# A root moved from GpSimd to VectorE before the first attention stream, and the last products of a two-layer block woven into score maxima

**Trace summary.** One profiled execution on the slowest core, in us unless ns is written; L12 is line 12 of the kernel. 1 busy time (PEld: TensorE's weight loads), 2 busy tenths in 40 slices (PEclk: granted clock), 3 DMA queues, 4 the chain that ended last, 5 costly groups with the idle time before them and its releaser, 6 DMA issues.

```text
span 1183.9 us, 18816 instructions
## 1 busy us (share of the span) xinstructions
PE 1016.2 (86%) x6667; PEld 676.7 (57%) x6669; DVE 698.9 (59%) x1430; ACT 525.0 (44%) x883; POOL 338.3 (29%) x647
## 2 busy tenths in 40 slices
PE   7499999999999687888988899974637978999998
PEld 4478888888887333333456558662314434657566
DVE  5864445445446378677565442685795755773753
ACT  3332222222243577665545541434663643554643
POOL 5133443433431646434343200333223100000000
PEclk9599999999999779988999989976677988999999
DMA  6301121121350000000000200020000000000000
GB/s 146 65 23 45 40 50 43 41 52 40 115 174 1 1 2 3 2 2 3 2 3 3 104 23 1 1 54 1 2 2 2 3 2 0 1 10 1 9 10 9
DMA packets 63068, 32.26 MB, mean 27 GB/s; under 512 B 47697, under 2 KB 61665, under 8 KB 62737
## 3 DMA queue, kind: packets, MB, share of 16 engines
q1 hardware_dynamic: 62992, 31.27, 10.0%
HBM read 29.81 MB, written 1.05 MB: 26 GB/s over the span
## 4 chain that ended last, share of the span: by engine, by line
PE 68%; DVE 16%; issue 4%; ACT 4%; POOL 3%; DMA 0%; POOLq 0%; DVEq 0%; ACTq 0%
PE bank L803 17%; PE bank L829 8%; PE bank L938 4%; PE bank L1227 3%; PE bank L1421 3%; PE bank L1156 3%; PE bank L1053 3%; PE bank L1021 2%; PE bank L983 2%; PE bank L1207 2%; DVE mx L2428 2%; PE bank L1260 1%; DVE mxc L2428 1%; PE bank L1037 1%; PE bank L1243 1%
## 5 line engine op out<-in xcount | busy, mean ns | idle before, releaser
L2428 DVE TENSOR_REDUCE mx<-bank 128x2 f32<-128x512 f32 (+1 forms) x176 | 117.9, 689 | 73.7 <-PE bank L1156 37.6
L1831 ACT ACTIVATE prob<-bank 128x512 f32<-128x512 f32 x176 | 103.0, 597 | 82.3 <-PE bank L1207 55.1
L1599 ACT ACTIVATE hhi<-hh 128x512 fp32r<-128x512 f32 x72 | 45.6, 634 | 156.4 <-DVE hh L2266 144.0
L2262 DVE TENSOR_TENSOR hu<-bank,sg 128x512 f32<-128x512 f32 x64 | 44.3, 692 | 92.7 <-PE bank L803 92.7
L803 PE MATMUL bank<-xh,wh 128*128 128x512 f32 x288 | 91.3, 398 | 0.3 <-DVE hh L2266 0.3
L803 PE MATMUL bank<-xlo,wh 128*128 128x512 f32 x288 | 90.8, 397 | 0.0
L803 PE MATMUL bank<-xh,wl 128*128 128x512 f32 x288 | 90.7, 396 | 0.0
L2254 DVE TENSOR_TENSOR hlo<-hh,hhi 128x512 fp32r<-128x512 f32 x72 | 57.1, 794 | 50.4 <-ACT hhi L1599 50.4
L2873 POOL TENSOR_TENSOR wl<-wraw,wh 128x512 fp32r<-128x512 f32 x72 | 81.2, 1128 | 13.0 <-POOL wh L2870 13.0
L2841 POOL TENSOR_TENSOR rs<-ve,power 128x4 f32<-128x4 f32 x16 | 19.6, 1228 | 213.6 <-DVE ve L2308 74.5
L1677 ACT ACTIVATE sg<-bank 128x512 f32<-128x512 f32 x72 | 43.2, 600 | 64.2 <-PE bank L803 64.2
(11 more groups left out here) (456 smaller groups left out, 2260.6 us busy)
## 6 DMA issues: line engine op xcount, KB each, us to landing
wraw<-in_L_ffn_wg_dram SPq DMA_DIRECT2D x64, 64.0 KB, 2.3
wraw<-in_L_ffn_wu_dram SPq DMA_DIRECT2D x64, 64.0 KB, 2.4
wraw<-in_L_ffn_wd_dram SPq DMA_DIRECT2D x32, 128.0 KB, 2.4
l_raw<-in_L_ffn_w_dram SPq DMA_DIRECT2D x2, 1024.0 KB, 7.2
mun<-in_L_ffn_mu_dram SPq DMA_DIRECT2D x1, 2048.0 KB, 7.7
xs<-in_x_dram SPq DMA_DIRECT2D x2, 512.0 KB, 4.4
w1s<-in_L_ffn_W_dram SPq DMA_DIRECT2D x2, 512.0 KB, 8.1
stage<-in_L_ffn_W_in_base_dram SPq DMA_DIRECT2D x1, 1024.0 KB, 8.2
```

The lines of the kernel that those rows point to most:

```text
L1599: return act.activation(dst, src, ACT.Copy, scale=scale)
L1831: act.activation(t.prob[k][:, :], bank[3 + n % 2][:, :], ACT.Exp).then_inc(S("probs"), 1)
L2262: tt(hu[k % 2][:, :], bank[4 + (n + 1) % 4][:, :], sg[k % 2][:, :], ALU.mult).then_inc(once("up_used"), 1)
L2428: V.reduce_max(out_, bank[n % 3][:, :].rearrange("p (h t) -> p h t", h=heads), AX, negate=True)\
```

**Starting point.**

| what | before |
|---|---|
| time, median of three (us) | 1189.42 |
| the profiled execution: time / span (us) | 1185.68 / 1183.9 |
| granted TensorE clock, mean of the span | 0.915 of full |
| busy: PE / DVE / ACT / POOL (us) | 1016.2 / 698.9 / 525.0 / 338.3 |
| granted clock from 385 to 444 us, from 829 to 917 us (slices of the page) | 0.7 and 0.7; 0.6, 0.7, 0.7 |
| VectorE's chain for one small tile of four columns, from one operation's start to the next (us) | 0.16 to 0.25 |
| VectorE's waits for the four last products (us) | 3.37, 0.76, 0.88, 0.76 |
| VectorE's copy of turned queries that stands beside the maxima, at 890.17 us (us) | 0.68 |
| the eight maxima of the third group on VectorE | 885.38 us, 4.88 us long |

**Task.**

```python
def _L2_ffn_ref(x, w1, b1, ln_g, ln_b, w2, b2):      # x: 4 x 256 x 256, w1: 1024 x 256, w2: 256 x 1024
    h = jax.nn.silu(bitlinear158(x, w1, b1))         # rms norm, rounding to 8 bits, ternary weights
    h = jax.nn.gelu(h, approximate=False)
    h = layer_norm(h, ln_g, ln_b)
    return bitlinear158(h, w2, b2)                   # the "last products" are of this line
...
x = x + jnp.tanh(g_ffn[0]) * _L0_ffn_ref(...)        # a mixture of 64 experts
x = x + jnp.tanh(g_xattn[1]) * _L1_xattn_ref(_layernorm(x, axis=-1), ctx_512, ctx_512)   # stream A
...
x = x + jnp.tanh(g_ffn[2]) * _L2_ffn_ref(_layernorm(x, axis=-1), ...)
x = x + jnp.tanh(g_xattn[3]) * _L3_xattn_ref(_layernorm(x, axis=-1), ctx_512, ctx_512, ...)   # stream C
```

**Patch.** Two things. For the eight tiles ahead of stream A, the root is computed by VectorE in nine dependent small operations (`rsqrt`), and GpSimd's `root` there is taken out of its program. In stream C the third group's eight score tiles and the four turnings and products of the block's second half are interleaved on TensorE, and the maxima and additions likewise on VectorE; the products' banks become 3 and 4 in turn (they were 0, 1 and 2), each with new waits, the last maximum goes between the question for the root and the wait for it, and GpSimd's root stands in front of the third group's split of maxima. The copy of turned queries on VectorE, which stood between the maxima and the additions, is now behind both.

```diff
--- before.py
+++ after.py
@@ -163,7 +163,7 @@
 
 
 L2_BANKS = ((4, 5, 6), (3, 4, 5))
-L2_LATE_BANKS = ((4, 5, 6), (0, 1, 2))
+L2_LATE_BANKS = ((4, 5, 6), (3, 4))
 Q2T_USE, DOWN_USE = (9, 10, 12, 14), (11, 13, 15, 16)
 L2_FREED = ([("q1T", 1)] + [("l2_pre", n + 1) for n in range(8)] +
             [("q2T", 1), ("q2T", 2), ("l2_rows", 1), ("q2T", 3), ("l2_rows", 2), ("q2T", 4), ("l2_rows", 3), ("l2_rows", 4)])
@@ -503,7 +503,10 @@
 
         def of_l2(h, n):
 
-            b = (L2_BANKS if n < Q2T_USE[0] else L2_LATE_BANKS)[h][n % 3]
+            if h == 1 and n >= Q2T_USE[0]:
+                b = L2_LATE_BANKS[1][(n - Q2T_USE[0]) % 2]
+            else:
+                b = (L2_BANKS if n < Q2T_USE[0] else L2_LATE_BANKS)[h][n % 3]
             return bank[b], bankb[b]
 
         def l2_rows_of(h, i):
@@ -1129,8 +1132,6 @@
                             has_left(("k", s, 1))
                     if n >= 3:
                         pe.wait_ge(S("maxed"), n - 2)
-                    if stream == "C" and n == 24:
-                        pe.wait_ge(S("l2_rows"), 2 * T0)
                     if L == "l1f":
                         i = 0 if k < 2 else 1
                         if i == 0:
@@ -1174,6 +1175,8 @@
                     to = bank[3 + n % 2]
                     if stream == "C" and n == 0:
                         pe.wait_ge(S("l2_pre"), 16)
+                    if stream == "C" and n in (16, 17):
+                        pe.wait_ge(S("l2_rows"), T0 + n - 13)
                     if stream == "A" and n == 0:
                         pe.wait_ge(once("prepared"), 1)
                         pe.wait_ge(once("prep_done"), len(PREP + PREPB))
@@ -1344,8 +1347,22 @@
                         for s in here("by_query"):
                             if stream == "C" and s == 2:
                                 if k == 7:
-                                    for n in range(8):
-                                        by_query(s, n)
+                                    by_query(s, 0)
+                                    by_query(s, 1)
+                                    by_query(s, 2)
+                                    turn_hidden(1, 0)
+                                    turn_hidden(1, 1)
+                                    by_query(s, 3)
+                                    l2_down(1, 0)
+                                    turn_hidden(1, 2)
+                                    by_query(s, 4)
+                                    l2_down(1, 1)
+                                    turn_hidden(1, 3)
+                                    by_query(s, 5)
+                                    l2_down(1, 2)
+                                    by_query(s, 6)
+                                    l2_down(1, 3)
+                                    by_query(s, 7)
                             elif k < tiles_of(groups[s][0]):
                                 by_query(s, k)
                         if stream == "A":
@@ -1356,8 +1373,6 @@
                                 turn_inputs(1)
                                 for i in range(T0):
                                     l2_up(1, i)
-                            if (sl, k) == (1, 7):
-                                l2_last(1)
                             if (sl, k) == X_TURNED_AT:
                                 turn_x(0)
                             if (sl, k) in LOGITS_AT:
@@ -1469,8 +1484,14 @@
 
             def l2_free(h, n):
 
-                if h == 1 and Q2T_USE[0] <= n < Q2T_USE[0] + 3:
-                    pe.wait_ge(S("maxed"), 24)
+                if h == 1 and n in Q2T_USE[0:2]:
+                    pe.wait_ge(S("probs"), 15 + Q2T_USE.index(n))
+                elif h == 1 and n in Q2T_USE[2:4]:
+                    pe.wait_ge(S("q2T"), T0 + Q2T_USE.index(n))
+                elif h == 1 and n in DOWN_USE[1:3]:
+                    pe.wait_ge(S("l2_rows"), T0 + DOWN_USE.index(n))
+                elif h == 1 and n in DOWN_USE:
+                    pe.wait_ge(S("q2T"), T0 + DOWN_USE.index(n) + 1)
                 elif n >= 3:
                     name, count = L2_FREED[n - 3]
                     pe.wait_ge(S(name), h * L2_TOTAL[name] + count)
@@ -2114,13 +2135,20 @@
                 return [stt(out=out_(i), in0=src(i), scalar=mv[:, i, 0:1], in1=w, op0=ALU.subtract, op1=ALU.mult)
                         for i in range(tiles)]
 
-            def stats_of(step, scale, tiles):
+            def stats_of(step, scale, tiles, beside=None):
 
                 step(*[V.bn_stats(bn[:, i, :], xs[:, i, :]) for i in tiles])
                 step(*[V.bn_aggr(mvx[:, i, :], bn[:, i, :]) for i in tiles])
                 t = slice(tiles[0], tiles[-1] + 1)
-                ask(ts(vex[:, t], mvx[:, t, 1], scale ** -2, 1e-5 * scale ** -2, ALU.mult, ALU.add))
-                root_made()
+                var = ts(vex[:, t], mvx[:, t, 1], scale ** -2, 1e-5 * scale ** -2, ALU.mult, ALU.add)
+                if len(tiles) > T0:
+                    step(var)
+                    rsqrt(step, rsx[:, t], vex[:, t])
+                else:
+                    ask(var)
+                    if beside:
+                        beside()
+                    root_made()
                 step(stt(out=nmx[:, t], in0=mvx[:, t, 0], scalar=-1.0, in1=rsx[:, t], op0=ALU.mult, op1=ALU.mult))
 
             def three_parts(step, parts, v, left):
@@ -2502,8 +2530,16 @@
                         for s in here("by_query"):
                             if stream == "C" and s == 2:
                                 if k == 7:
-                                    for n in range(8):
-                                        max_of(s, n)
+                                    max_of(s, 0)
+                                    max_of(s, 1)
+                                    max_of(s, 2)
+                                    dve.wait_ge(S("l2_bias"), 2)
+                                    for i in range(T0):
+                                        max_of(s, 3 + i)
+                                        l2_add_row(1, i)
+                                    dve.wait_ge(S("l2_rows"), 2 * T0)
+                                    stats_of(step, 0.25, range(T0, 2 * T0), lambda: max_of(s, 7))
+                                    dve.sem_inc(S("ln_x"), 1)
                             elif k < tiles_of(groups[s][0]):
                                 max_of(s, k)
                         if k == 4:
@@ -2550,10 +2586,6 @@
                                 l2_norm2(1)
                                 l2_shift(1)
                                 l2_round_hidden(1)
-                            if (sl, k) == (1, 7):
-                                l2_add(1)
-                                stats_of(step, 0.25, range(T0, 2 * T0))
-                                dve.sem_inc(S("ln_x"), 1)
                             if (sl, k) == (7, 5):
                                 norm_tokens(step, 0)
                             if (sl, k) in LOGITS_MAX_AT:
@@ -2715,14 +2747,18 @@
                     ts(h2[:, i, :], h2[:, i, :], l2v[:, 52 + i:53 + i], ROUND, ALU.mult, ALU.add).then_inc(S("l2_r2"), 1)
                 step(ts(l2v[:, 48:52], l2v[:, 48:52], gates[:, 6:7], None, ALU.mult))
 
+            def l2_add_row(h, i):
+
+                row = l2_rows_of(h, i)
+                dve.wait_ge(S("l2_down"), T0 * h + i + 1)
+                stt(out=row, in0=of_l2(h, DOWN_USE[i])[0][:, 0:D], scalar=l2v[:, 48 + i:49 + i], in1=row,
+                    op0=ALU.mult, op1=ALU.add).then_inc(S("l2_rows"), 1)
+
             def l2_add(h):
 
                 dve.wait_ge(S("l2_bias"), h + 1)
                 for i in tiles:
-                    row = l2_rows_of(h, i)
-                    dve.wait_ge(S("l2_down"), T0 * h + i + 1)
-                    stt(out=row, in0=of_l2(h, DOWN_USE[i])[0][:, 0:D], scalar=l2v[:, 48 + i:49 + i], in1=row,
-                        op0=ALU.mult, op1=ALU.add).then_inc(S("l2_rows"), 1)
+                    l2_add_row(h, i)
                 dve.wait_ge(S("l2_rows"), T0 * (h + 1))
 
             for f in range(F1 // P):
@@ -2892,7 +2928,6 @@
                 split(E // 2 // SLOTN, k, shared=True)
             end_loop(3, [n for n in STAGES[2] if n])
             step = Steps(pool, S("pool_step_b"))
-            root(rsx[:, :], vex[:, :])
             step(G.memset(qst[:, :, :], 0.0))
             step(G.memset(kstx[:, :, :, :], 1.0))
             for t_, d in ((vstx, 9), (vstf, 17)):
@@ -3011,10 +3046,10 @@
                 keys(0)
                 for sl in range(-4, S_ + (1 if stream == "A" else 2)):
                     here = lambda what: standing_there(stream, what, sl)
+                    if stream == "C" and sl == 2:
+                        root(rsx[:, T0:2 * T0], vex[:, T0:2 * T0])
                     for s in here("maxima"):
                         max_parts(s)
-                    if stream == "C" and sl == 2:
-                        root(rsx[:, T0:2 * T0], vex[:, T0:2 * T0])
                     for s in here("parts"):
```

**After the run.**

| what | before | after |
|---|---|---|
| time, median (us) | 1189.93 (1187.84 to 1190.53, 4 executions) | 1174.07 (1168.30 to 1174.41, 4 executions) |
| profiled execution: time / span (us) | 1185.68 / 1183.9 | 1174.17 / 1172.4 |
| granted TensorE clock, mean of the span | 0.915 | 0.923 |

A forecast was written before the change was run, and what follows sets the result against it. It took two chains that nothing else covers, with TensorE idle in each, as the bound: ahead of stream A and in stream C. 7.5 + 3 = 10.5 us less gave 1178.5 us, range 1173.5 to 1183.5.

The forecast's parts named there:

- 7.5 us in front of stream A: Ahead of stream A: GpSimd's clearing and first keys run in its idle time, so queries start earlier; 7.5 us counted.
- 3 us in stream C: Stream C, second half: weaving brings the statistics and nmx about 3 us earlier, and the remaining groups with them.
- VectorE's nine small operations: Root ahead of stream A: nine operations of about 0.21 us take 1.9 us, as long as GpSimd's way; nothing lost.
- 7.8 us there: Stream A's first queries: start at about 393.5 for 401.33, all on the path since every group hangs on the first.
- one or two us more: Both stretches: less idle time ahead may lift TensorE's clock and give this, or another engine may partly eat the gain.
- a start some 4 us earlier: Stream C's last products: quantised rows are ready from 883 to 886.4, so the woven chain starts some 4 us earlier.
- 1 us given back: Woven chain in stream C: five score tiles between its parts and two banks instead of three cost about 1 us.
- granted clock at 0.7 in both stretches: TensorE ahead of stream A and in stream C: clock taken as 0.7; less idle ahead may lift it.
- strongest case for the other side: Woven order delays third group's scores beyond the chain's gain, stream A's clock falls longer: 1191 us; slower given 0.02.

The follow-up runs named there:

- the woven kernel whose clearing comes later: The change with the root ahead of stream A given back to GpSimd, so only stream C's products are woven: 1182.34 us, ratio 0.9946 against the kernel before.

**Why the prediction was right.**

Forecast was 1178.5 us, between 1173.5 and 1183.5, by 7.5 us in front of stream A plus 3 us in stream C. Measured were 1174.07 us, 15.9 us less than before. The direction and both mechanisms were right, both sizes too small, and the range held the median by 0.6 us only (one of its four executions, at 1168.30 us, lies below the range). By marks inside the traces, the change takes 9.9 us ahead of and in stream A and 6.4 us in and behind stream C.

The main cause: GpSimd's program had the root in front of 10.3 us of clearing and first keys that need nothing of it, and GpSimd took them up only behind the root. It sat idle for 23.04 us, then did all of it while TensorE waited 8.95 us. With the root gone from its place the clearing ran in the idle time, and TensorE had the first turned queries 13.1 us behind the first addition of the experts' result, in place of 21.0 us.

- In front of stream A the prediction held that VectorE's nine small operations are as long as the way over GpSimd, and that the order of the work is what is gained. Right. With the root still made by GpSimd but behind the clearing and the keys, the first queries came after 13.12 us, with VectorE's root after 13.13 us. With VectorE's root and GpSimd made to wait, they came after 21.36 us and the kernel took 1186.71 us, ratio 0.9995 (0.9970 to 1.0020).
- It read 7.8 us there, all on the path, and counted 7.5. It was 7.9 us at the first queries. Of the 2 us more in this stretch 1.5 had come by the first exponential: behind a shorter idle stretch of TensorE the granted clock was at half (1.2 GHz) for 20.5 us in place of 30.7 us. I had named the clock as worth "one or two us more" and left it out of the sum. That such a gain lasts is not certain: with the idle stretch of the kernel before filled with products that nothing reads, the first exponential came 2.3 us sooner, and some 80 us on all of it was gone. The Trainium skill ("TensorE: Matmul & The Clock Gate", Part 1) says of the clock that the throttled state is the default and that activity releases it; its table of states has 1.2 and 2.4 GHz. The records of all traces agree on the two levels, with 0.50 and 1.00 and nothing else.
- For the woven chain it forecast a start some 4 us earlier, with 1 us given back. The difference was about right, its terms weren't. The first turning starts 7.0 us earlier, since TensorE had been free and waited only for ScalarE's first quantised rows, and 3.3 us are given back to the score tiles between the parts. The last addition comes 3.8 us earlier, and so does nmx, the last number of the layer norm behind it (3.77 us).
- Its 3 us in stream C is the term that was most mis-sized: 6.4 us were measured, in every trace with the weave but one (383.3 to 383.5 us from the first half's rounding to the end, for 389.7 to 389.9). I stopped counting at nmx. The lead was 4.74 us at the 25th exponential of stream C and 3.65 us at VectorE's copy `rbc` (194.27 us behind that rounding before, 190.62 after). The other 2.7 us come in the next 10 us of the kernel before: from `rbc` to the fourth column maximum `cmx` it took 10.51 us, and 7.80 us after. There the clock is low in the kernel before and not in the kernel after:

```profile
989.20:996.00 6.80, 5.65 (x19) 4.15 (x18) 3.38 (x9) 1.10 (x2) 0.00 (x0) 0.50 0.00 0
977.70:984.50 6.80, 4.31 (x25) 3.40 (x26) 3.59 (x11) 0.98 (x2) 0.00 (x0) 1.00 0.00 0
```

- So far as the traces tell, the weave itself gives some 3.7 us, near the forecast, and 2.7 us are luck in where a low stretch falls. None of the traces with the weave has it, but neither have the three traces in the old order in which nmx came 2.0 us late, and they take 7.8 us there as well. With the last maximum put back in front of the statistics, nmx came 0.7 us later and the end 3.2 us, with a low stretch of 10.2 us in place of 3.4 us in work that kept TensorE over 92% busy. Why the low stretches come where they do was not settled. What the order of the products, their two banks and the moved copy give each was not measured.
- The prediction had TensorE's granted clock at 0.7 in both stretches and hoped that less idle time ahead might lift it. In the woven stretch it hardly did: the first eight products took 1.86 us, the last 1.03. Filling the idle time ahead with products that nothing reads left nmx at the same 103.91 us behind the first half's rounding, but the first products were still slow, so the clock's price for them was not measured. In the old order a price shows, though not at the end: in a trace of the root on VectorE alone two of the four groups of products took 1.89 us, nmx came 109.70 us behind that rounding, for 107.68, and the end 389.91 us behind it, for 389.72.
- Its strongest case for the other side was that the woven order holds up the third group's scores. The score tiles did cost the chain 3.3 us, less than it gained, and no execution of the kernel after took more than 1174.41 us, where that case has 1191.

The median difference (15.9 us) and the sum of the two stretches (16.3 us) agree, although the first pair of spans differs by 11.5 us only: the traced execution of the kernel after had lost 4.8 us ahead of both changed places. The agreement to half a microsecond is in part chance, since the kernel before alone varies by 3.9 us in the first of the two stretches.

**What to carry to other kernels.**

Ask of every engine that waits long in front of a stage what stands behind the wait in its program and needs nothing of it; moving such work in front of the wait took 7.9 us off, whichever engine then did the waited-for operation. When a chain of small hand-overs between three engines stands behind a block of independent work, weave the two, and put on the tail only what the next stage needs. For a change of 1%, compare marks inside the traces and not spans: two executions of one kernel differed here by 5.0 us at the start, and others by 3.9 to 4.5 us from the start of stream A to the next block. And ask of such marks too whether a gain lasts: 2.3 us gained at one mark were gone 80 us on, and 2.0 us lost at another were back some 100 us on.

**What the runs showed of the hardware.**

- The granted clock's low stretches wander between executions of the same kernel: the kernel before took 411.4 and 415.2 us for the same stretch of work in two traces, and its executions lay between 1181.25 and 1194.66 us. The Trainium skill ("TensorE: Matmul & The Clock Gate", Part 1) says that the number of slow products at a kernel's start varies from run to run; the traces agree (in two traces of one kernel the clock's first recorded rise came at 19.5 and at 32.0 us), and show such variation in the middle of a kernel as well.
- Filling TensorE's idle time with products that nothing reads holds the clock up and need not pay: 2.3 us gained at the start of stream A and given back within 80 us, nothing ahead of the weave (where the clock fell again 4.9 us behind the filling), nothing at the start of the span, though the low stretch there fell from 30.7 to 13.7 us.
- The clearing on GpSimd takes longer beside a busy VectorE: 1.38 us for a tile that took 0.42 us when it stood alone, and 0.83 us for the keys' subtraction of 0.43 us. VectorE pays as well: its operation on 128 x 2048 numbers beside that tile took 2.60 us, and 1.28 us in the woven kernel whose clearing comes later. The two rows, with the clearing beside it and without:

```profile
374.26 2.60 DVE L2313 TENSOR_SCALAR l_raw<-l_raw,st 128x2048 f32<-128x2048 f32 x1
374.20 1.28 DVE L2309 TENSOR_SCALAR l_raw<-l_raw,st 128x2048 f32<-128x2048 f32 x1
```

Hidden in idle time it cost nothing: the first addition of the experts' result came at 387.57 us with the early clearing and at 387.52 us without. The Trainium skill ("GPSIMD Engine Reference", section 8, "Key points") says that GpSimd shares its interfaces to the on-chip memory (SBUF) with VectorE, and that the two contend when VectorE's instruction is in a 2-port mode or has two inputs there. The keys' subtraction agrees: VectorE had `hlo<-hh,hhi`, with two such inputs, beside it for most of its time. The 2.60 us operation has one such tile as input, and no trace shows its mode.
